# A sort whose first round reads the gate features from PSUM, without the copy to SBUF, and with the features made one pair later

### Which function is being tuned?

```python
for i in range(E):                       # E = 16, D = 192, K = 96
    gate_feature = hidden_states * pe[i] @ gate_w + gate_b
    gate_weight, gate_idx = jax.lax.top_k(gate_feature, K)
    gate_weight = jax.nn.softmax(gate_weight, axis=-1)
    gathered = jnp.take_along_axis(hidden_states, gate_idx, axis=-1)
    y = y + _moe_mlp(gathered * gate_weight, eg_w[i], eu_w[i], ed_w[i])
```

### Which lines change?

The buffer `gs` and ScalarE's copy are gone. The first round of the sort reads bank 0. VectorE counts up a new semaphore in its second round, once both replacements of the first round are done, and TensorE waits for it before it writes the next gate features. These are now those of pair P + 2, and they are made before step 3 of pair P instead of after step 17.

```diff
@@ TensorE
     def gate(P, q):
         pe.wait_ge(s_hT, 1)
         if not isinstance(P, int) or P > 0:
-            pe.wait_ge(s_gs, P)
+            pe.wait_ge(s_gu, P)
@@ TensorE, pair
         if sh:
             pe.wait_ge(s_u, w)
             shared_up(SHARED[q], 0)
+        if not (last and q > 5):
+            if q == 6:
+                pe.wait_ge(s_hT, numbers(t, 5)[1] + 1)
+            gate(P + 2, (q + 2) % PAIRS)
         front(P, 3, par)
...
         front(P, 17, par)
         if prior:
             down(u0 + 1, lambda c: edn[:, c, x0 + 1, :])
-        if not (last and q > 4):
-            if q == 5:
-                pe.wait_ge(s_hT, u + 1)
-            gate(P + 3, (q + 3) % PAIRS)
@@ TensorE, ahead of the first pair
         gate(0, 0)
         gate(1, 1)
-        gate(2, 2)
@@ ScalarE
-    def gate(P, par):
-        act.wait_ge(s_g, P + 1)
-        af(gs[:, par, :, :].rearrange("p a d -> p (a d)"), banks[0][:, 0:2 * D],
-           ACT.Copy).then_inc(s_gs, 1)
@@ ScalarE, pair
             shift_high(P + 1, (q + 1) % 2)
-        if not (last and q > 4):
-            gate(P + 3, (q + 1) % 2)
         front(P, 18)
@@ VectorE, sort
-        start(s_gs, P + 1)
+        start(s_g, P + 1)
         for r in range(ROUNDS):
-            src = [gs[:, par, e, :] if r == 0 else left[:, e, :] for e in range(2)]
+            src = [banks[0][:, e * D:(e + 1) * D] if r == 0 else left[:, e, :] for e in range(2)]
...
             for e in range(2):
                 if r:
                     dve.wait_ge(dch, replaced - 1 + e)
+                    if r == 1 and e:
+                        dve.sem_inc(s_gu, 1)
                 ve.max(v[e], src[e]).then_inc(dch, 1)
```

More of the change, by code:

```diff
@@ L185, in build @@
         xbd = sb("xbd", [128, GROUPS, GT, LP])
-        gs = sb("gs", [128, 2, 2, D])
         left = sb("left", [128, 2, D])
@@ L278, in build @@
         s_g = sem("gate_features")
-        s_gs = sem("gate_features_copied")
+        s_gu = sem("gate_features_used")
         s_so = sem("sorted")
@@ L1039, in _ @@
             turned(0, xT)
-            gate(0, 0)
-            gate(1, 1)
             act.sem_clear(ach)
             exps(0, 0)
-            gate(2, 0)
             shift_high(0, 0)
```

### Where does the old version spend its time?

The page is one execution under the profiler, slowest core; times in us unless marked ns, Lnnn a source line. Parts: engine busy times, 40 slices in busy tenths (PEclk is TensorE's granted clock), DMA queues, the critical chain, the costliest instruction groups (busy, mean ns, idle before and its releaser), DMA issues. The chain is left out here.

```text
span 19203.4 us, 547995 instructions
## 1 busy us (share of the span) xinstructions
PE 16228.8 (85%) x137424; PEld 8867.5 (46%) x137424; DVE 17847.6 (93%) x94498; ACT 14304.2 (74%) x35671; POOL 9642.2 (50%) x18053
## 2 busy tenths in 40 slices
PE   8998888888888888888888888888888888888888
PEld 6776444444444444444444444444444444444444
DVE  4445999999999999999999999999999999999998
ACT  2223887777777777787787777777877777778777
POOL 0000555555555555555555555555555555555555
PEclk9998988888888888888888888888888888888888
DMA  1000000000000000000000000000000000000000
GB/s 45 29 27 21 5 5 5 5 5 5 5 5 5 5 5 5 5 5 5 5 5 5 5 5 5 5 5 5 5 5 5 5 5 5 5 5 5 5 5 4
DMA packets 520432, 145.90 MB, mean 8 GB/s; under 512 B 439995, under 2 KB 507926, under 8 KB 516694
## 3 DMA queue, kind: packets, MB, share of 16 engines
q1 hardware_dynamic: 516886, 106.31, 2.9%
HBM read 76.98 MB, written 29.20 MB: 6 GB/s over the span
## 5 line engine op out<-in xcount | busy, mean ns | idle before, releaser
L937 ACT ACTIVATE space<-bank,hrow 128x384 f32<-128x384 f32 x12672 | 7110.9, 582 | 372.9 <-PE bank L643 293.3
L1377 DVE FIND_INDEX8 idx<-vals,left 128x8 uint16<-128x192 f32 x17424 | 5908.8, 351 | 0.0
L1374 DVE MAX8 vals<-left 128x8 f32<-128x192 f32 x17424 | 5305.5, 346 | 0.0
L643 PE MATMUL bank<-ab,spread 128*128 128x192 f16 x25344 | 4571.0, 270 | 868.6 <-ACT space L937 785.0
L1381 DVE MATCH_REPLACE8 left<-vals,left 128x192 f32<-128x192 f32 x15840 | 5299.1, 342 | 0.0
L1116 POOL TENSOR_TENSOR space<-space,mask 128x384 f32<-128x384 f32 x3168 | 2890.5, 912 | 2517.5 <-ACT space L943 2517.2
L643 PEld LDWEIGHTS bank<-ab,spread 128*128 128x128 f16 x25344 | 1983.1, 102 | 4278.1 <-ACT space L937 1825.0
L654 PE MATMUL zbank<-space,xbd 128*32 128x192 f32 x50688 | 3779.3, 374 | 0.6 <-ACT space L937 0.3
L933 ACT ACTIVATE mask<-bank,hrow 128x384 bf16<-128x384 f32 x3168 | 1848.6, 584 | 1907.4 <-PE bank L638 1906.2
L638 PE MATMUL bank<-low,spread_l 128*128 128x192 f16 x12672 | 1823.7, 274 | 1490.6 <-ACT low L924 1160.6
L638 PEld LDWEIGHTS bank<-low,spread_l 128*128 128x128 f16 x12672 | 1109.7, 105 | 2339.9 <-ACT space L937 1659.9
(11 more groups left out here) (166 smaller groups left out, 23000.1 us busy)
## 6 DMA issues: line engine op xcount, KB each, us to landing
space<-in_x SPq DMA_DIRECT2D x64, 594.0 KB, 4.3
xbd<-xn_scratch SPq DMA_DIRECT2D x1584, 6.0 KB, 1.7
h_scratch<-hout SPq DMA_DIRECT2D x64, 148.5 KB
ht<-h_scratch SPq DMA_DIRECT2D x99, 96.0 KB, 1.9
xn_scratch<-xn SPq DMA_DIRECT2D x99, 96.0 KB, 1.6
hres<-h_scratch SPq DMA_DIRECT2D x99, 96.0 KB, 1.9
out<-ot SPq DMA_DIRECT2D x99, 96.0 KB, 1.6
edn<-in_ed_w SPq DMA_DIRECT2D x2, 1152.0 KB
```

What stands on the lines that cost most here:

```text
L643: ins = mm(banks[1 + n % 2][:, i * D:(i + 1) * D], spread[:, g % HALFG, :], ab[:, par, g // HALFG, :, :].rearrange("p e k -> p (e k)"), st ...
L937: af(onehot[:, j, :], src, ACT.Relu, bias=hrow[:, 0:1]).then_inc(s_oh, 1)
L1374: ve.max(v[e], src[e]).then_inc(dch, 1)
L1377: ins = ve.max_index(idx[:, par, e, 8 * r:8 * r + 8], v[e], src[e])
```

### What were the times without the change?

| | |
|---|---|
| median of 3 runs | 19210.02 us (19205.39 to 19210.4) |
| profiled execution, its own time | 19205.6 us |
| span of the profiled execution | 19203.4 us |
| VectorE (DVE) busy | 17847.6 us, 93% |
| TensorE (PE) busy | 16228.8 us, 85% |
| ScalarE (ACT) busy | 14304.2 us, 74% |
| GpSimd (POOL) busy | 9642.2 us, 50% |
| DVE busy from 12000 to 13000 us | 983.11 us |
| ACT busy from 12000 to 13000 us | 794.74 us |
| ScalarE's copy to `gs`, median, times | 468 ns, 792 |

### What happened to the run time?

Slower: a run takes 1.3% more time than it did.

| | before | after |
|---|---|---|
| median | 19210.21 us (19205.39 to 19215.5, 4 runs) | 19456.79 us (19440.93 to 19467.18, 4 runs) |
| span of the profiled execution | 19203.4 us | 19454.4 us |
| VectorE busy | 17847.6 us | 17873.0 us |
| ScalarE busy | 14304.2 us | 13992.6 us |
| TensorE busy | 16228.8 us | 16150.7 us |

The ratio is 1.0128, with a 95% interval of 1.011 to 1.0145: slower by 247 us. VectorE is busy for only 25 us more. The other 225 us or so are idle time of VectorE, so it had something new to wait for.

The account below looks back on a forecast made before the run. The prediction took VectorE to bound the kernel in the expert stage. It summed 19,210 + 14 for PSUM reads - 0.5 for the first copy to about 19,222 us, between 19,195 and 19,290.

Parts of the forecast that it names:

- ScalarE waits for the sort: At the exponentials, ScalarE was said to wait for VectorE's sort, so work removed beside the sort falls off the path.
- no new wait: At the gate matmul, the previous sort's first round is over eight steps earlier; features are read about twelve steps later: 0 us.
- The PSUM reads: In VectorE's sort, six reads per pair from PSUM, each 3 ns slower, were to add 14 us over 792 pairs.
- the increment: The added semaphore increment on VectorE, between two dependent maxima of the sort, was priced at 0 us.
- The removed copy: ScalarE's copy, 468 ns in each of 792 pairs, 371 us busy; only the first, 0.5 us, was to be gained.
- VectorE's pause at the start of the tile loop: Before a tile's first maximum, 91 pauses of 2.7 us in 16,000 us; moving the gate features should not change it.
- an exposed increment: Between two dependent maxima, the increment might show 76 ns, adding 60 us, for 19,284 us; slower overall had chance 0.28.

### Why was the prediction wrong?

**The main cause.** The change moved the gate matmuls from the end of a pair to its first steps. There, among the first of the pair's 20 one-hot gathering steps, they lie on a loop that runs from each pair to the next through TensorE, ScalarE and GpSimd and had only 0.25 us of slack per pair beside VectorE's sorts. The kernel took 19456.8 us instead of 19210.2. With only the matmuls put back to the end of the pair (and for one pair further ahead again), the copy still gone and the sort still reading PSUM, it took 19217.7 us, beside 19212.4 for the kernel before (ratio 1.0002, 0.9992 to 1.0011). With only the matmuls moved early in the kernel before, the copy kept and moved along with them, it took 19430.9 us. An extra block of the same matmuls, with nothing else of the change, took the kernel before to 19635.1 us when it stood among the first steps, and left it at 19202.3 us at the end of the pair.

**The step that failed.** The prediction said that ScalarE waits for the sort, so that what is done beside it is off the path, and that it expected no new wait. It looked at whether the features would be ready for the sort, and they were: from 3000 to 19000 us VectorE never waits for them. It did not price what the moved block does to the steps behind it, and so put the move at nothing. On the first five steps it added 1.39 us per pair; ScalarE's waits for TensorE at the one-hot steps other than 0, 5, 10 and 15 grew from 273 to 1490 us. Of this 0.57 us came back in the following five steps, 0.34 us at the pair's end, where neither the copy nor the matmuls stand any more (with the copy kept and both moved early the end took the same 2.34 us), and 0.19 us of ScalarE's waiting for the sort was consumed. The indices took 0.06 us longer. That leaves 1.39 - 0.57 - 0.34 - 0.19 + 0.06 = 0.35 us per pair over the 620 pairs read, 277 us over 792 pairs; over 776 pairs it is 0.31 us, 246 us, and 247 were measured.

**What had misled.** VectorE was busy for 983 of 1000 us and, but for 10 us in 21 short waits for GpSimd, stood only at the start of the tile loop. That says that it bounds the kernel as it is, not how far behind the others are. How little slack they had stood in other rows: ScalarE waited for the sort 167 times in some 730 pairs, 145 us in all. After the change it was 50 times, 35 us.

**The new wait is a symptom.** VectorE stood 195 us at the normalisation of the next tile, waiting for GpSimd. With that instruction put three rounds later the wait fell to 17.5 us and the kernel still took 19418.7 us: 125 and 72 us of waiting had come up at two instructions of the output's normalisation.

**The clock.** The granted clock was at its lower level, 1.2 GHz, at the start of 78% of the early gate blocks, and at the upper, 2.4 GHz, at all of the late ones before (over 620 pairs); the gate matmuls took 717 ns instead of 487 on average. TensorE had idled at the boundary of the pair ahead of them. The move did not lower the clock of the first steps, whose mean was 0.70 of full speed before and 0.72 after: it put the block where the clock was low already. That is part of its price. A block that began at the lower level took 2.55 us, one at the upper 1.47. But the block costs time at the upper level too: in the fourth pair of a tile, where the clock stayed at the upper level through the first steps, they took 5.67 us after and 4.38 before (24 and 49 pairs), and with a mean clock under 0.6 of full speed 9.61 and 6.73 (12 and 7 pairs). How much of the 247 us would be left if the clock never fell was not tried. With the block after step 7 its matmuls took 522 ns, and the kernel 19511.2 us. Why that place is no better is open; its trace shows ScalarE waiting 967 us for the transposes right behind the block, against 148.

**What was right.** The PSUM reads and the increment are nearly free. The prediction gave 14 us and 0 us; together they lengthen a sort by 0.03 us, 23 us in all, VectorE is busy for 25 us more, and the kernel with both, and the matmuls late, lies 5 us above the one before, which is within the interval of the ratio. (The prediction's own terms add up to 19,223.5 us, not 19,222, which changes nothing.) The removed copy, 371 us of ScalarE by the prediction and 312 us less busy time in the trace, brought no gain: without it and with the matmuls late the kernel was as fast as before. VectorE's pause at the start of the tile loop stayed, 247 us against 249. The case for a slower kernel that the prediction named, an exposed increment, did not occur.

**A tempting price.** By the table in "VectorE: DVE Perf Modes" of the Trainium skill, section "The TRN2 errata — SBUF-src ops pay a fixed extra latency per instruction", an operation from PSUM has 120 fixed cycles against 58 from SBUF at 0.96 GHz. The estimate from it would be 62 / 0.96 = 65 ns x 6 x 792 = 307 us, close to the loss. The trace does not agree: the maxima take 347 ns from the bank and 345 from SBUF, the searches 355 and 351, the replacements 346 and 342, and a first round of six such reads grew by 0.03 us, not by 6 x 65 ns = 0.39. The kernel that reads PSUM with the block late settles it at 5 us. A sum that comes near the measured loss is no proof.

### What carries over to other kernels?

An engine that is busy all the time hides how close the second is. Before moving work, follow the other engines' loop from one repetition to the next and find its slack, which is the time in which they wait for the busy engine; a block put into this loop costs what the steps behind it do not win back, beyond that slack: here 0.31 us per pair, of a block of 2.3 us. The same block can be free in a hole of the loop, where its engine waits for another's result anyway, and a wait that moves on when its instruction is put later tells of a slow loop, not of a bad place.

### What did the runs show of the hardware?

- `MAX8`, `FIND_INDEX8` and `MATCH_REPLACE8` on 192 columns read a PSUM bank 2 to 4 ns slower than SBUF (347 against 345 ns, 355 against 351, 346 against 342), and a round of two of each takes 1.85 us from the bank and 1.82 from SBUF (medians over 700 sorts). The length of a record is safely compared only within one trace: in the profiled execution with the copy kept and the matmuls early the maxima, all from SBUF, have 426 ns, and yet start as densely, a round in 1.82 us. With the normalisation put later they have 408 ns from the bank and 387 from `left`, and the first round still takes 1.85 us.
- With the gate block issued twice at the end of each pair the mean granted clock was 0.935 instead of 0.887, and the kernel was not slower (ratio 0.9993, 0.9984 to 1.0003). "TensorE: Matmul & The Clock Gate" of the Trainium skill, section "What's actually happening", says that "the default state is throttled, and activity releases the throttle"; the trace agrees, 0.935 with 16482.6 us of TensorE busy, against 0.887 with 16228.8. Added work is not the only way there: with the block once, between steps 18 and 19, and no copy, the clock was 0.921 with 15957.7 us busy. And the extra early block had 0.930 and cost 423 us: the clock's mean does not tell whether the loop got shorter.
